# A 512-step GRU recurrence: 32 bodies of 16 steps written out, instead of one body in an engine loop

### What is the reference?

```python
h = tok(x)                                  # embedding, gate, 5 experts
h = h + attention(layernorm(h))
# ffn(layernorm(h)):
def step(h, inp):
    xz_t, xr_t, xc_t = inp
    z = sigmoid(xz_t + h @ Wwz.T + bwz)
    r = sigmoid(xr_t + h @ Wwr.T + bwr)
    c = tanh(xc_t + h * r @ Ww.T + bw)
    h_new = z * h + (1.0 - z) * c
    return h_new, h_new
_, hs = scan(step, h0, (xz, xr, xc))
out = h + sigmoid(hs @ Wo.T + bo)
```

### Which lines change?

The first 16 steps and the loop become one Python loop over 32 packs, so that every pack is written out with constants on each of the five streams, and no stream jumps back within the recurrence. The flag `first` is still true for the first body alone. The engine loop of the front part stays.

```diff
             def pack(n):
                 for i in range(PACK):
                     body(rows(eng, n, BODY * PACK, BODY * i), rows(eng, n, 2 * PACK, 2 * i),
-                         rows(eng, n, 16 * PACK, 16 * i), isinstance(n, int) and i == 0)
-
-            pack(0)
-            with eng.Fori(1, S // BODY // PACK) as n:
+                         rows(eng, n, 16 * PACK, 16 * i), isinstance(n, int) and n == 0 and i == 0)
+
+            for n in range(S // BODY // PACK):
                 pack(n)
```

### What did one profiled run look like?

The page is one execution under the profiler, slowest core; times in us unless marked ns, Lnnn a source line. Parts: engine busy times, 40 slices in busy tenths (PEclk is TensorE's granted clock), DMA queues, the critical chain, the costliest instruction groups (busy, mean ns, idle before and its releaser), DMA issues.

```text
span 2031.4 us, 102253 instructions
## 1 busy us (share of the span) xinstructions
PE 1856.9 (91%) x38986; PEld 1663.6 (82%) x38986; DVE 1637.8 (81%) x9579; ACT 738.8 (36%) x3618; POOL 870.8 (43%) x2278
## 2 busy tenths in 40 slices
PE   4999999998898999999999999899999999999988
PEld 3787888886797888888888888788888888888888
DVE  5877777776797888888888888878888888888887
ACT  1545454545233333333333333333333333333333
POOL 5666666661243333333333333333333333333333
PEclk8999999999999999999999999999999999999999
DMA  2111111110000000000000000000000000000000
GB/s 59 33 40 34 39 34 40 32 41 18 16 17 14 14 14 17 14 14 17 14 14 16 15 14 17 14 14 14 15 16 14 16 15 14 16 15 14 16 15 14
DMA packets 56238, 41.55 MB, mean 20 GB/s; under 512 B 3732, under 2 KB 53426, under 8 KB 55864
## 3 DMA queue, kind: packets, MB, share of 16 engines
q1 hardware_dynamic: 51768, 27.11, 4.6%
q0 software_dynamic: 4096, 8.46, 2.0%
HBM read 18.78 MB, written 16.78 MB: 18 GB/s over the span
## 4 chain that ended last, share of the span: by engine, by line
PE 61%; issue 9%; DVE 6%; ACT 1%; POOL 1%; DMA 0%; POOLq 0%; DVEq 0%
PE bank L744 61%; DVE u_b L651 3%; DVE u L648 2%; DVE u_a L647 2%; ACT c L453 1%; POOL rstd L349 0%; DMA emb<-table,ids_now 0%; POOL emb L311 0%; DVE xf L583 0%; PE bank L669 0%; ACT scan_x L406 0%; POOLq L55 0%; POOLq L179 0%; POOL scales L369 0%; POOL gwork L334 0%
## 5 line engine op out<-in xcount | busy, mean ns | idle before, releaser
L446 ACT ACTIVATE r<-bank 128x32 f32<-128x32 f32 x1024 | 153.0, 198 | 690.3 <-PE bank L744 690.3
L744 PE MATMUL bank<-scan_x,w_x 128*128 (+1 forms) x1548 | 372.9, 324 | 1.1 <-ACT scan_x L406 1.1
L381 POOL TENSOR_TENSOR rh<-r,h 128x32 f32<-128x32 f32 x512 | 134.4, 262 | 536.1 <-ACT r L446 536.1
L383 POOL TENSOR_TENSOR zh<-z,h 128x64 f32<-128x64 f32 x512 | 195.8, 383 | 369.4 <-ACT z L450 369.4
L744 PE MATMUL bank<-u_a,w_h 128*128 128x32 f16 x4096 | 211.4, 179 | 112.0 <-issue 111.7
L629 DVE TENSOR_TENSOR rh_a<-r,h 128x32 f16<-128x32 f32 x1024 | 181.5, 219 | 127.6 <-ACT r L446 120.8
L744 PEld LDWEIGHTS bank<-u_a,w_h 128*128 128x128 f16 x4096 | 167.2, 97 | 117.5 <-issue 114.6
L744 PEld LDWEIGHTS bank<-scan_x,w_x 128*128 128x128 f32 x1548 | 239.3, 195 | 1.8 <-ACT scan_x L406 1.5
L648 DVE TENSOR_TENSOR u<-c,omz 128x32 f32<-128x32 f32 x1024 | 240.0, 234 | 0.1
L744 PE MATMUL bank<-u_b,w_h 128*128 128x32 f16 x4096 | 207.9, 179 | 10.9
L448 ACT ACTIVATE one_less_z<-bank 128x64 f32<-128x64 f32 x512 | 115.0, 225 | 278.5 <-PE bank L744 278.5
(11 more groups left out here) (112 smaller groups left out, 4427.3 us busy)
## 6 DMA issues: line engine op xcount, KB each, us to landing
residual_scratch<-h SPq DMA_DIRECT2D x32, 256.0 KB, 2.4
res<-residual_scratch SPq DMA_DIRECT2D x128, 64.0 KB
out<-fin SPq DMA_DIRECT2D x128, 64.0 KB
emb<-table,ids_now POOLq DMA_INDIRECT x128, 2.8
w_h_in<-whT SPq DMA_DIRECT2D x1, 768.0 KB, 5.5
w_x<-wxT SPq DMA_DIRECT2D x1, 384.0 KB, 3.9
w_expert_in<-expert_wT SPq DMA_DIRECT2D x1, 320.0 KB, 3.0
const<-consts SPq DMA_DIRECT2D x1, 131.5 KB, 2.5
```

Of the source, the lines that this page charges most:

```text
L381: nc.gpsimd.tensor_tensor(rh[:, 0], r[:, 0], old[:, 0], ALU.mult).then_inc(g["rh"][0], 1)
L383: nc.gpsimd.tensor_tensor(zh[:], z[:], old, ALU.mult).then_inc(g["zh"], 1)
L446: nc.scalar.activation(r[:, m], pre_r[q][m][:, k:k + B], ACT.Sigmoid).then_inc(g["r"][m], 1)
L744: return mm(dst, w, x, start=first, stop=last, skip_group_check=True)
```

### How long did it take before?

| | before |
|---|---|
| time, median | 2028.84 us |
| profiled execution, its span | 2031.4 us |
| instructions | 102253 |
| PE busy | 1856.9 us (91%) |
| DVE busy | 1637.8 us (81%) |
| ACT busy | 738.8 us (36%) |
| POOL busy | 870.8 us (43%) |
| chain that ended last: PE L744 | 61% |
| chain that ended last: issue | 9% |
| instruction queue q8, whole span | 356 packets, 5.83 MB |
| instruction queue q8, from 1000 to 1500 us | 116 packets, 1.90 MB |

### What was predicted before the run?

PE was taken to set the pace in the recurrence. Removing 30 jumps of 4.47 us, 134 us, leaves 1895 us; with 4 us allowed for small stalls the forecast was 1899 us, range 1888 to 1922 us.

### What happened to the run time?

The kernel now needs 6.3% less time.

| | before | after |
|---|---|---|
| time, median | 2029.27 us (2028.24 to 2030.72, 4 runs) | 1902.11 us (1901.38 to 1903.21, 4 runs) |
| profiled execution, its span | 2031.4 us | 1899.8 us |
| recurrence in the trace: start, end of PE's last piece of the chain | 520.09, 2024.95 us | 519.52, 1893.39 us |
| its length | 1504.9 us | 1373.9 us |
| longest wait of PE or its weight loads for "issue" (before: 620 to 1960 us; after: 700 to 1890 us) | 4.6 us | 0.2 us |

The ratio is 0.9373, 95% interval 0.9359 to 0.9386: 127.2 us less. The recurrence alone is 131.0 us shorter in the trace (1504.9 - 1373.9), and nearly the whole difference of the two profiled executions (131.6 us) lies in it. Most of the difference from 127.2 is chance: the profiled execution before was slower than the median, its span alone being 2031.4 us.

The account below looks back on a forecast made before the run.

Parts of the forecast that it names:

- Once per pass PE stands idle for 3.3 to 4.2 us, on the path, and it is the jump: Recurrence loop: PE idles 3.3 to 4.2 us each pass while its stream is brought in again from the loop's head.
- all other engines had finished by then: During PE's idle stretch of 3.3 to 4.2 us per pass, all the other engines have finished their work.
- A pass holds 4.47 us more than its steps need, 30 times, 134 us: Loop: a pass takes 47.23 us, written-out code 42.76 us; 30 jumps, all on the path, cost 134 us.
- 42.76: Expected us for sixteen written-out steps, from 10.69 us for four steps between two like pieces of the chain.
- Part of it is the clock behind the stretch: Of 4.47 us per pass, some 3.6 is idle; the rest is PE's clock at 0.66 afterwards, then 1.00 again.
- Nothing within a step gets shorter: Steps with constants before the loop keep the same pace as those within it, so no gain inside steps.
- 4 us for small stalls: Allowance of 4 us over the whole kernel for added waiting for new code.
- Straight code asks for no higher rate of fetching than the loop did: Instruction queue: loop passes already bring their code in again, 1.90 MB in 500 us; straight code needs no higher rate.
- the rival of the prediction: Prefetch of never-used code falls behind over 4.5 us per pack, gain gone; at 5.5 us, about 2060 us; slower: chance 0.03.

### Why was the prediction right?

**The cause.** The kernel became 127.2 us faster (2029.27 to 1902.11 us) because PE's stream no longer jumps back over a pass that is too long for its head to be still at hand. Each of the 30 jumps had left PE idle for 3.72 us on average, 111.7 us in all, and at the lower clock for a few us more. The cause was shown from four sides. With PE alone written out, and all other engines left in their loops, the kernel took 1902.89 us; with all but PE written out, 2033.63 us. With a loop of 8 steps, twice the jumps, it took 1913.32 us, and the instruction queue of PE moved 0.34 MB instead of 5.83 MB. With the loop of 16 steps kept on every engine but PE's pass cut from 2289 to 1521 instructions, by leaving out 24 of the 64 small matmuls of each step, no wait of PE or its weight loads on issue was longer than 0.5 us and the queue moved 0.33 MB (one run).

DVE showed the same with a limit of its own: as the only stream in a loop, with 32 steps and 611 instructions in its pass, it stood idle for 2.8 us per jump, and the kernel took 1945.26 us. Its pass of 16 steps, 307 instructions, had no such stretch. No length between 1521 and 2289 was run for PE, and none between 307 and 611 for DVE.

The Trainium skill's "Runtime: NRT & Kernel Launch", section Instruction fetch mechanics, says that PE holds 128 KiB of code, 2048 instructions, and most other engines 32 KiB, 512 instructions, filled in blocks of 16 KiB. The trace and runs agree: PE's passes of 2289 instructions paid and those of 1521 and about 1145 did not, DVE's pass of 611 paid and its pass of 307 did not, and the packets of the queue are 16.4 KB each. The same section of the Trainium skill says that a taken branch must wait for code if its target is not in the current window of two blocks. For PE the runs decide against the two blocks: its pass of 1521 instructions, 97 KB by the 146 KB of the full pass, jumped back with no wait on issue over 0.5 us.

**Steps of the prediction, one by one:**

- *Once per pass PE stands idle for 3.3 to 4.2 us, on the path, and it is the jump.* Right; over all 30 the range is 3.26 to 4.47 us. The written-out kernel has no such stretch, and with 32 steps per pass there are 14, of 3.59 us on average, for 1957.27 us. That all other engines had finished by then is not quite so: in the stretch that begins at 987.75 us DVE still worked until 988.67 us, and from 989 us on all stood still.
- *A pass holds 4.47 us more than its steps need, 30 times, 134 us.* Right in kind, a little large. The recurrence became 131.0 us shorter in the trace, 4.37 us per jump, and the kernel by the medians 127.2 us, 4.24 us per jump. Written-out code ran at 42.93 us per sixteen steps over the whole recurrence (42.84 between like pauses within it), not 42.76.
- *Part of it is the clock behind the stretch.* Right. Behind the jumps looked at the clock was 0.50 for 3 to 6 us; after the change it is 1.00 in the 200 us windows from 700 us on. The stretches themselves come to 30 times 3.72, or 112 us. The other 19 us of the 131, 0.65 us per jump, are the slow part behind them, less the small pauses that came instead: behind two of the stretches PE's next 126 matmuls took 5.22 and 5.38 us, where 4.50 is the undisturbed time.
- *Nothing within a step gets shorter.* Right: four steps take 10.67 us, against 10.69 before. The register operands cost little, as the loop of 8 steps, which has them in 496 of 512 steps, shows with 11.2 us over the written-out kernel, its 61 jumps included.
- *4 us for small stalls.* The term was a little small. Sixteen steps took 0.17 us more than assumed, 5.3 us over 31 packs, and pauses of 0.32 us in front of DVE, every 171 us, are part of that. They come from writing out the other four streams: with PE alone written out they are absent, with all but PE written out they are there, and PE waits 14 times, 2.7 us in all. Writing out the four engines beside PE, with PE left in its loop, made the kernel 4.9 us slower, though with PE written out too it made no difference (1902.11 against 1902.89 us). Why these two differ was not tested.
- *Straight code asks for no higher rate of fetching than the loop did.* Right for PE, whose queue moved 146 KB per sixteen steps after and 179 KB per pass before, and wrong for the rest. The other four streams had brought in no code in the loop between 1000 and 1500 us and brought in 0.38 MB after, so that all queues together moved 2.08 MB where it had been 1.90. This was harmless beyond the small pauses: the rival of the prediction, fetching that falls behind by 4.5 us or more per sixteen steps, did not come about.

What the prediction did not see, though its number came out within its range all the same, is that "the jump" was too wide a name. It is not the jump that costs 4.24 us, but a jump over a long pass, and in this kernel that was PE's alone. Fixed at 4.24 us per jump, the loop of 8 steps would have taken 2161 us; it took 1913.32.

### What carries over to other kernels?

Where the chain of waits shows one idle stretch per pass that nothing releases ("issue"), look at the queue that brings instructions: if it moves the loop's whole code in every pass, the engine is fetching it again behind each jump. Two cures come out nearly alike: write that one engine's stream out (1902.89 us here, the others left in loops), or make its pass shorter (8 steps, 1913.32 us, with a far smaller program). Making PE's pass longer still only thins the cost out (1957.27 us with 32 steps), and can carry a second engine over its own limit: with 32 steps in DVE's pass, DVE as the only looped stream cost 3 us per jump.

### What did the hardware show beyond that?

- A jump whose target is at hand costs PE 0.18 us, against about 3.7 us of idle time where it isn't. For DVE the idle time was 2.8 us.
- A loop that is too long fetches more than it uses: 33 KB per pass, two packets, went past the loop's end or were fetched twice. Which of the two it was was not looked into.
- One stretch of 3.44 us was followed, one microsecond after PE had begun again, by some 3 us at the lower level of the clock; behind others the lower level was there at once and held for up to 6 us. The Trainium skill's "TensorE: Matmul & The Clock Gate", Part 1, gives two states of PE's clock, 1.2 and 2.4 GHz. The rows agree, with 0.50 and 1.00 and mixed values where a window holds a change.
- Taking 24 of 64 small matmuls out of each step did not shorten the step: 2.78 us against 2.67. PE's granted clock was then 0.74 from 1100 to 1200 us instead of 1.00, though neither PE nor its weight loads had an idle time over 0.8 us from 530 us on. In the six windows of 10 us with a clock of 0.94 or more the step took some 2.7 us too. So the clock took back about 0.1 us per step, and the rest of what the matmuls might have given went into waiting: weight loads waited for DVE's `u_a` 336 times, 110 us in all. What in that kernel's pattern lowers the clock was not tested.
